# A decoder layer: the order of the first transfers, of the first root and of the clearings

**Profile.** One profiled execution on the slowest core, in us unless ns is written; L12 is line 12 of the kernel. 1 busy time (PEld: TensorE's weight loads), 2 busy tenths in 40 slices (PEclk: granted clock), 3 DMA queues, 4 the chain that ended last, 5 costly groups with the idle time before them and its releaser, 6 DMA issues.

```text
span 259.2 us, 4004 instructions; the slowest of 8 cores (255.0 to 259.2 us)
## 1 busy us (share of the span) xinstructions
PE 236.4 (91%) x1346; PEld 162.7 (63%) x1346; DVE 160.2 (62%) x540; ACT 118.7 (46%) x198; POOL 117.7 (45%) x94
## 2 busy tenths in 40 slices
PE   6289999799889989899999999899989999999992
PEld 6288679343657644565934444454569888988881
DVE  2278793855656797899199989538137462333325
ACT  1052443447242530276456658769954442616200
POOL 8921848233649633052950012685353760424203
PEclk9869999979999999999999999999999999999998
DMA  6970085976267575391207774523451342050004
GB/s 159 260 225 18 21 226 147 256 228 149 95 210 155 112 176 71 79 135 18 86 8 194 88 155 50 162 91 92 151 149 52 94 114 81 3 162 0 3 0 162
DMA packets 26100, 30.03 MB, mean 116 GB/s; under 512 B 3544, under 2 KB 15448, under 8 KB 26072
## 3 DMA queue, kind: packets, MB, share of 16 engines
q1 hardware_dynamic: 26080, 29.78, 45.8%
HBM read 23.71 MB, written 5.87 MB: 114 GB/s over the span
## 4 chain that ended last, share of the span: by engine, by line
PE 60%; DVE 20%; issue 8%; POOL 5%; DMA 3%; SPq 2%; ACT 1%; DVEq 0%; POOLq 0%; ACTq 0%
PE proj L896 16%; PE up L1059 10%; PE down L1075 10%; DVE max L793 7%; PE score L1001 4%; DVE cross_row_max L793 4%; PE heads_ps L1026 4%; PE max L973 3%; PE score L1004 3%; PE sums_ps L1026 3%; DMA self_q_stack<-self_q_rows 2%; PE proj L908 2%; POOL cross_k_stack L511 1%; POOL cross_k_stack L509 1%; PE proj L928 1%
## 5 line engine op out<-in xcount | busy, mean ns | idle before, releaser
L793 DVE CUSTOM_DVE_ANT_0 max<-max,mask_q 128x256 f32<-128x256 f32 x128 | 49.9, 456 | 2.2 <-issue 2.1
L643 ACT ACTIVATE probs<-score,padc_f 128x512 f32<-128x512 f32 x56 | 37.3, 691 | 16.7 <-PE score L1004 14.6
L866 DVE CAST hid<-h 128x256 fp32r<-128x256 f16 (+1 forms) x28 | 18.3, 666 | 28.8 <-ACT h L670 17.0
L1059 PE MATMUL up<-xf,w0r 128*128 128x256 f32 (+1 forms) x224 | 32.1, 299 | 1.1 <-ACT h L670 1.1
L538 POOL TENSOR_TENSOR w0r<-stage,w0r 128x1024 fp32r<-128x1024 f32 x8 | 19.5, 2440 | 29.1 <-ACT w0r L589 29.1
L1059 PEld LDWEIGHTS up<-xf,w0r 128*128 128x128 f32 x224 | 29.8, 190 | 3.9 <-issue 2.1
L973 PE MATMUL max<-cross_k_blocks,q 128*128 128x512 f32 x64 | 29.5, 485 | 2.0 <-DVE cross_row_max L793 1.5
L1075 PE MATMUL down<-w1r,hid 128*128 128x512 f32 x128 | 31.1, 393 | 0.0
L670 ACT ACTIVATE h<-up,bias 128x256 f16<-128x256 f32 (+1 forms) x28 | 13.8, 502 | 29.8 <-PE up L1059 22.7
L1075 PEld LDWEIGHTS down<-w1r,hid 128*128 128x128 f32 x128 | 23.5, 188 | 5.1 <-DVE hid L866 0.5
L538 POOL TENSOR_TENSOR w1r<-stage,w1r 128x1024 fp32r<-128x1024 f32 x8 | 19.2, 2406 | 16.4 <-ACT w1r L589 16.4
(11 more groups left out here) (142 smaller groups left out, 385.8 us busy)
## 6 DMA issues: line engine op xcount, KB each, us to landing
stage<-in_w SPq DMA_DIRECT2D x16, 512.0 KB, 4.2
self_q_stack<-self_q_rows SPq DMA_DIRECT2D x12, 256.0 KB, 5.6
cross_q_stack<-cross_q_rows SPq DMA_DIRECT2D x12, 256.0 KB, 6.2
self_q_rows<-q SPq DMA_DIRECT2D x8, 256.0 KB, 3.6
cross_q_rows<-q SPq DMA_DIRECT2D x8, 256.0 KB, 3.0
probs<-in_self_wq SPq DMA_DIRECT2D x2, 512.0 KB, 5.8
x_keep<-in_x SPq DMA_DIRECT2D x4, 256.0 KB, 6.7
stage<-in_ctx_t SPq DMA_DIRECT2D x2, 512.0 KB, 7.4
```

The lines of the kernel that those rows point to most:

```text
L643: act.activation(probs[:, place, u % 4, :], score_bank(A, m, u)[1][:, :], ACT.Exp, bias=pad, scale=A.scale).then_inc(A.exp_done, 1)
L793: mx = dve.tensor_tensor_reduce(one, one, mask_q[m][:, qt, :], 1.0, -FLOOR, ALU.add, ALU.max, A.row_max[:, qt, blk + j, c:c + 1])
L866: dve.tensor_copy(hid[:, n % RING, cols], h16[:, n % 2, cols]).then_inc(hid_ready, 1)
L1059: mm = pe.matmul(up_ps[n % 2][:, t0 * P:t1 * P], w0r[f // 4 % 3][h][:, k, f % 4 * P:(f % 4 + 1) * P], xf[:, k, t0 * P:t1 * P], start=(k == ...
```

**Timings so far.**

| | before |
|---|---|
| time, median of 3 runs | 263.62 us (263.49 to 264.48) |
| profiled execution, span of the slowest core | 259.2 us |
| spans of the eight cores | 255.0 to 259.2 us |
| PE busy | 236.4 us (91%) |
| DVE busy | 160.2 us (62%) |
| ACT busy | 118.7 us (46%) |
| POOL busy | 117.7 us (45%) |
| bytes moved, mean rate | 30.03 MB, 116 GB/s |

**Reference program.**

```python
x = x + attn(layernorm(x), Wqkv, bqkv, out_w, out_b)          # 16 heads of 32, one k/v head, causal
x = x + xattn(layernorm(x), ctx, mask, pad, Wq, Wk, Wv, Wo)   # 32 heads of 16, 8 key/value groups
x = x + ffn(layernorm(x), W0, bias0, W1, bias1)               # 512 -> 2048 -> 512, GELU, float16 steps
# x: (16, 256, 512); ctx: (16, 256, 512)
def _layernorm(x, axis=-1, eps=1e-05):
    m = jnp.mean(x, axis=axis, keepdims=True)
    v = jnp.var(x, axis=axis, keepdims=True)
    return (x - m) / jnp.sqrt(v + eps)
```

**Modification.**

- The rows of batch 0 and then the biases of self attention are the first transfers that SyncE issues; the biases and masks of cross attention come after the rows of batch 1.
- The first three weight chunks are issued by ScalarE, as its first three steps, on its own queue.
- On GpSimd the first root and the first bias step stand ahead of `set_ones` (the clearing of a cross key stack); the second `set_ones` comes after the second root.
- On ScalarE the first weight chunk is rounded before the first turned tile. On VectorE `set_idents` is the first step, `split_low 0` stands ahead of both turned tiles, `set_masks` stands behind the normalised rows of batch 1, and the first low part of the queries stands ahead of those rows.
- `keep_warm` runs 26 matmuls at the start (28 before) and 6 after the first turn (14 before).

```diff
--- before.py
+++ after.py
@@ -38,7 +38,8 @@
 SPLIT_CHUNKS = FC // 4 * 3
 FFN_STEPS = [(f, NT * m, NT * (m + 1)) for m in range(B) for f in range(SPLIT_CHUNKS)] + [(f, 0, TT) for f in range(SPLIT_CHUNKS, FC)]
 NSTEPS = len(FFN_STEPS)
-WARM_UP = 28
+WARM_UP = 26
+WARM_AFTER_TURN = 6
 LAG = 2
 FFN_NORMS = [(0, 0, 1), (1, 0), (1, 1)]
 
@@ -89,7 +90,7 @@
 
 
 SYNC_ORDER = """
-load_chunk 0-1, load_x 0, load_biases C, load_chunk 2, load_biases S, load_x 1, load_chunk 3, load_pad 0, load_chunk 4, stack_k S0,
+load_x 0, load_biases S, load_x 1, load_biases C, load_chunk 3, load_pad 0, load_chunk 4, stack_k S0,
 spill_q S0, load_chunk 5, load_pad 1, spill_shift S0.0, stack_q S0.0, stack_shift S0.0, spill_shift S0.1, stack_q S0.1, stack_shift S0.1,
 load_chunk 6-7, spill_q S1, load_chunk 8, stack_q S1.0, load_chunk 9, spill_shift S1.0, stack_k S1, stack_shift S1.0, spill_k C0,
 load_chunk 10-11, spill_shift S1.1, load_ffn_biases, stack_q S1.1, stack_k C0, stack_shift S1.1, spill_q C0, stack_q C0.0,
@@ -98,13 +99,13 @@
 load_chunk 16-27
 """
 POOL_ORDER = """
-set_ones 0-1, root S0, bias_residual S0.0, root S1, split_low 3, bias_residual S0.1, bias_residual S1.0-1, query_mask 0-1, split_low 4-9,
+root S0, bias_residual S0.0, set_ones 0, root S1, set_ones 1, split_low 3, bias_residual S0.1, bias_residual S1.0-1, query_mask 0-1, split_low 4-9,
 root C0, bias_residual C0.0, k_spread C0, clear_stack 0-1, bias_residual C0.1, split_low 10, root C1, k_spread C1, bias_residual C1.0,
 split_low 11, bias_residual C1.1, head_low C0.0, split_low 12-13, head_low C0.1, split_low 14-15, ffn_root 0.0.1, split_low 16-22,
 ffn_root 1.0-1, split_low 23-27
 """
 SCALAR_ORDER = """
-turned_high S0.0, split_high 0, turned_high S0.1, split_high 1-2, k_high S0, v_bias S0, q_high S0.0, split_high 3, q_high S0.1,
+load_first 0-2, split_high 0, turned_high S0.0-1, split_high 1-2, k_high S0, v_bias S0, q_high S0.0, split_high 3, q_high S0.1,
 turned_high S1.0-1, k_high S1, shift_copy S0.0, v_bias S1, split_high 4-5, shift_copy S0.1, q_high S1.0-1, exponential S0.0-5,
 split_high 6, exponential S0.6-9, k_high C0, head_high S0.0, exponential S0.10-11, split_high 7-8, head_high S0.1, shift_copy S1.0,
 split_high 9, exponential S1.0, v_bias C0, exponential S1.1, shift_copy S1.1, exponential S1.2-3, turned_high C0.0-1, q_high C0.0-1,
@@ -118,8 +119,8 @@
 split_high 25, gelu 18-23, split_high 26-27, gelu 24-27
 """
 VECTOR_ORDER = """
-norm_stats S0, norm_apply S0, turned_low S0.0, set_idents, split_low 0, turned_low S0.1, set_masks, split_low 1-2, k_low S0, k_spread S0,
-v_for_use S0, norm_stats S1, norm_apply S1, q_low S0.0, max_scan S0.0-1, q_low S0.1, max_scan S0.2-4, turned_low S1.0-1, max_scan S0.5-6,
+set_idents, norm_stats S0, norm_apply S0, split_low 0, turned_low S0.0-1, split_low 1-2, k_low S0, k_spread S0, v_for_use S0,
+norm_stats S1, q_low S0.0, norm_apply S1, set_masks, max_scan S0.0-1, q_low S0.1, max_scan S0.2-4, turned_low S1.0-1, max_scan S0.5-6,
 shifts S0.0, max_scan S0.7-8, k_low S1, max_scan S0.9-10, k_spread S1, v_for_use S1, max_scan S0.11, shifts S0.1, max_scan S1.0-3,
 q_low S1.0-1, max_scan S1.4-5, invert S0.0, max_scan S1.6-7, shifts S1.0, normalise S0.0, max_scan S1.8-10, head_low S0.0, k_low C0,
 invert S0.1, normalise S0.1, add_residual S0.0, head_low S0.1, max_scan S1.11, shifts S1.1, add_residual S0.1, norm_stats C0,
@@ -398,11 +399,10 @@
 
             def load_chunk(n):
                 if n < FIRST:
-                    sp.dma_start(staged(n), chunks[n][0]).then_inc(first_in[n], 16)
-                else:
-                    if n - 2 >= FIRST:
-                        sp.wait_ge(*chunk_done(n - 2))
-                    sp.dma_start(staged(n), chunks[n][0]).then_inc(chunk_in[n % 2], 16)
+                    raise ValueError("the first chunks are issued by ScalarE")
+                if n - 2 >= FIRST:
+                    sp.wait_ge(*chunk_done(n - 2))
+                sp.dma_start(staged(n), chunks[n][0]).then_inc(chunk_in[n % 2], 16)
 
             def load_biases(A):
                 biases_in = self_biases_in if A.causal else cross_biases_in
@@ -578,6 +578,9 @@
         def _(act):
             probs_group = [0]
             probs_read = {}
+
+            def load_first(n):
+                act.dma_start(staged(n), chunks[n][0]).then_inc(first_in[n], 16)
 
             def split_high(n):
                 if n < FIRST:
@@ -669,7 +672,7 @@
                     act.wait_ge(hid_ready, n - 1)
                 act.activation(h16[:, n % 2, cols], up_ps[n % 2][:, cols], ACT.Gelu, bias=bias0[:, f:f + 1]).then_inc(gelu_done, 1)
 
-            do = dict(split_high=split_high, turned_high=turned_high, q_high=q_high, k_high=k_high, v_bias=v_bias, shift_copy=shift_copy, exponential=exponential,
+            do = dict(load_first=load_first, split_high=split_high, turned_high=turned_high, q_high=q_high, k_high=k_high, v_bias=v_bias, shift_copy=shift_copy, exponential=exponential,
                       head_high=head_high, ffn_turned=ffn_turned, gelu=gelu)
             for step, args in steps(SCALAR_ORDER, SELF, CROSS):
                 do[step](*args)
@@ -909,7 +912,7 @@
                 mm.then_inc(A.t_ready, 1)
                 freed[f"proj{t}"] = (A.xt_lo, NT * m + t + 1)
                 if A.causal and (m, t) == (0, NT - 1):
-                    keep_warm(WARM_UP // 2)
+                    keep_warm(WARM_AFTER_TURN)
 
             def projected_ready(A, m, chunk):
 
```

**Effect.** Change in run time: +3.0%.

| | before | changed |
|---|---|---|
| time, median | 263.56 us (262.27 to 264.48) | 270.83 us (269.47 to 272.18) |
| ratio to before | | 1.0297, interval 1.0223 to 1.0371 |
| span of the slowest core, profiled execution | 259.2 us | 269.0 us |
| spans of the eight cores | 255.0 to 259.2 us | 258.8 to 269.0 us |
| VectorE busy, slowest core | 160.2 us | 173.3 us |

What follows compares the result with a forecast made beforehand. The prediction took the opening chain up to the first projection as the bound: 3.6 + 1.0 + 1.4 = 6.0 us, less 0.5, stated as a 5.4 us gain. It forecast 258.2 us, range 256.6 to 260.4.

Steps and rivals of the forecast that it cites:

- The step that failed: VectorE's mask writes, moved to just before the first scans, together with later query transfers sharing queues: 0.5 us taken off.
- an earlier opening: All later work hangs on the opening chain and TensorE is then mostly full, so its shift reaches the end nearly whole.
- The rows of batch 0 in memory at 6.6 us: Opening transfers: rows issued first, sharing the transfer engines with weights at 240 GB/s, arrive about 2.4 us earlier.
- the turn at 10.1: Opening on TensorE: the turn starts at about 10.1 us instead of 13.70, following the root.
- 6.0 us gained up to the first projection: Opening chain: 3.6 us from the root, 1.0 from the turn and 1.4 from the warming matmuls.
- the earlier root: Opening: the root starts right after statistics, at about 8.3 us, no longer behind a clearing; 3.6 us earlier.
- a turn at full clock: Opening on TensorE: after a wait of only about 2 us the clock is full and the turn 1 us shorter.
- fewer warming matmuls: Before the projections: 6 warming matmuls take about 1.3 us where 14 took 2.7, a gain of 1.4 us.
- The slower case that it named: Projections: half clock doubles 3.28 and 6.00 us, +9.3 against 4.2 gained, about 268.7 us; chance of any slower result 0.04.

**Why the prediction was wrong.**

The prediction was 258.2 us, between 256.6 and 260.4, a gain of 5.4 us; the changed kernel took 270.8 us, 7.3 us more than the 263.6 us of before.

**Main cause.** The change put VectorE's mask writes, and a clearing on GpSimd, into the stretch just ahead of the first scans (VectorE's maxima over the scores), where TensorE can go no further without VectorE. A `tensor_scalar` instruction of VectorE that comes second there stands still while a GpSimd instruction runs. On the slowest core the two normalisations of batch 1 went from 1.01 to 3.70 us and the three mask writes from 0.8 to 5.1 us, and TensorE waited 7.1 us. That this is the cause and not a companion was shown by one added wait that keeps GpSimd silent until the masks are written: with nothing else altered the time fell from 270.8 to 260.6 us, below the kernel before (263.4 us; ratio 0.9867, interval 0.9784 to 0.995). From the other side, moving only the mask writes in the kernel before cost 4.5 us (267.9 against 263.4, ratio 1.0154, interval 1.0037 to 1.0271; 4.1 us by the other pair of medians, 266.4 against 262.3).

The Trainium skill has this behaviour on its page "SBUF — State Buffer", section "Who interferes with whom": VectorE and GpSimd share one pair of memory ports, `tensor_scalar`, copy and cast can enter a mode that takes both of VectorE's, and whoever comes second is blocked for the whole instruction instead of sharing bandwidth; `tensor_reduce` never contends. The traces agree: the 0.42 us write took 2.61 us when a 2.46 us subtraction of GpSimd had begun 0.14 us earlier, and the scans (`TENSOR_REDUCE`) kept 1.29 us for two beside a clearing.

**Where the 7.3 us lie.** The opening gained 4.8 us: the query projection started at 17.54 us instead of 22.36, mean of the cores. The first scan nevertheless started at 31.39 instead of 29.05, so 7.2 us were lost between the two and the scan came 2.3 us late. Behind the first scan another 4.9 us were lost (time less start of the first scan: 239.4 us against 234.5). In sum 2.3 + 4.9 = 7.2 us. The loss behind the first scan goes with a second collision: the key blocks of batch 1, four `tensor_scalar` writes of VectorE that took at most 1.5 us on every core before, now met GpSimd's query mask, or the subtraction behind it, on most cores. TensorE waited 3.9 to 4.5 us for the shift that VectorE writes behind them on the four cores where they took 4.6 us or more, and 1.8 us on the two where they took 2.5. On the two cores where they stayed short (1.1 and 1.5 us) it did not wait, and the rest of the span behind the first scan took 228.4 and 228.5 us, as before (228.8, mean of the cores); on the other six it took 232.1 to 237.8. The lower clock after the first standstill is not what made the difference: in the 6 us from 32 us on it was 0.65 and 0.80 on those two cores, and 0.88 on core 2, which took 234.8. After TensorE's second wait its clock was lower again (0.61 from 50 to 56 us on the slowest core); what that cost by itself was not separated.

**The step that failed.** The prediction took off 0.5 us for the mask writes ahead of the first scans. It saw the right place and mis-sized the term: even undisturbed the three writes take 0.8 us, and beside GpSimd they took 5.1 on the slowest core. It did not ask what GpSimd would be doing beside them at the new place. For the second clearing at its new place, and for VectorE's steps beside it, the sum has no term at all; the two normalisations took 2.7 us more there. In the old order both clearings were over by 11.94 us, ahead of the first root, and from 15.65 to 27.14 us GpSimd had nothing to do but the second root; in the new order the second clearing started right behind the second root, beside the very normalisation that this root releases. The second collision, at the key blocks of batch 1, has no term either.

**Does the shift reach the end?** The prediction held that an earlier opening would carry through nearly whole. With GpSimd kept silent until the masks are written the first scan came 4.2 us earlier than before (24.83 against 29.05 us, mean of the cores) and the whole kernel 2.8 us (260.6 against 263.4; 1.7 us against its other median, 262.3). So about two thirds or less arrived there, with the key blocks of batch 1 at 2.2 us instead of 1.1 to 1.5. Whether the shift arrives whole without any collision is not shown; in the change as it stood none of it did.

**The sizes of the opening.** The prediction had the rows of batch 0 in memory at 6.6 us, the turn at 10.1 and 6.0 us gained up to the first projection: 3.6 by the earlier root, 1.0 by a turn at full clock, 1.4 by fewer warming matmuls. On the slowest core the statistics of the first tile could start at 4.42 and those of the second only at 7.84, with 1.38 MB of weights under way on the other queue; the root started at 8.99 and the turn at 10.67, 3.0 us earlier than before. The shorter wait ahead of the turn was expected to leave the full clock, and mostly did not: TensorE was idle for 3.06 us instead of 5.45, the clock in the turn's stretch was 0.50, and the turn took the same 1.97 us. Over the cores the turn took 1.97 us on five, and 1.78, 1.60 and 1.11 on the others. The warming matmuls took 1.45 us instead of 2.94, as expected. That makes 3.0 + 0 + 1.5 = 4.5 us on the slowest core, and 4.8 us up to the query projection in the mean of the cores. The sum itself has a small slip: 6.0 less 0.5 is 5.5, not 5.4. One meeting lies in the opening too: the key blocks of batch 0, 1.1 us on every core before, now ran beside the first clearing and took 1.1 to 5.0 us; on core 4, with 5.0, the query projection stood for 1.5 us in its middle.

**The slower case that it named.** It was a clock that stays at half through the projections because 6 warming matmuls replace 14, with 268.7 us (the 4.2 us that it counts as gained there come from no rows that it names). That the measured time is near it is chance; the reason is another: the query projection ran 48 matmuls in 6.01 us at clock 1.00, as before. The same numbers of warming matmuls stood in the run with the added wait, at 260.6 us.

**What to carry to other kernels.**

Before a VectorE step is moved, look at what GpSimd does at the new place: a `tensor_scalar` of 0.4 us that starts just behind a GpSimd instruction of 2.5 us takes 2.6 us, and no wait is shown, only a longer duration. If such a step is on the critical path, hold GpSimd back for its length by a semaphore; here that was worth 10 us net (270.8 to 260.6). Then look where the later steps land: with that wait the key blocks of batch 1 met another instruction of GpSimd, and took 2.2 us instead of 1.1. The same instruction with a longer duration in one trace than in the other is the sign to look for.

**What the runs showed of the hardware.**

- The delay is one of whole instructions. The first of a row of short ones may slip in ahead (0.42 us); later ones then end just behind the end of a GpSimd instruction: 1.48 us and 1.22 us beside bias steps of 1.44, 2.55 us beside a subtraction of 2.40. An instruction on 4 elements of each partition took 1.22 us instead of 0.17.
- It also goes the other way: on core 3 of the kernel before with the masks alone moved, two mask writes of 0.41 us kept their length, and GpSimd's subtraction, recorded 0.04 us ahead of them, took 3.03 us instead of 2.4.
- Clearings, which read nothing, block as well: two normalisations took 4.02 us beside clearings of 1.81 and 1.96, instead of 1.01.
- The loss differs by core, in one program on one input: the key blocks of batch 1 took from 1.13 to 6.46 us, as each core's VectorE met GpSimd at another moment. Core spans lay 4.2 us apart before and 10.2 after.
